# A two-layer graph network on one core: context and scores side by side on TensorE, and another order of work on every engine

## The edit

TensorE's steady slot goes from

Wh(t-4), scores(t), half of QK(t), context(t-2), edges(t-4), half of QK(t), output product(t-2), h product(t-5), values(t+2)

to

values(t+1), half of QK(t), context(t-2), scores(t), half of QK(t), edges(t-4), h product(t-5), output product(t-2), Wh(t-3).

So context is followed directly by scores, values are made one slot later and Wh one slot earlier. The other engines take a new order as well, in the ramp, the slots and the drain; no operation is added or left out. Two waits are added (the mask of barred pairs on its adjacency, the turn of the largest weights on the scales), and the SyncE slot takes its four loop counts at its start. Of ramp and drain the diff below shows TensorE's ramp and the first part of TensorE's drain; the rest are moves of calls alone.

```diff
@@ sync
             def load_x_norm(u):
-                    at = u if n.turn is None else n.turn * TURNS + u
+                    at = n(u)
...
             def slot(t):
+
+                for k in (1, 2, 7, -6):
+                    n(t + k)
+                store_y(t - 6)
                 h2_split(t - 3)
                 load_x_res(t + 1)
                 turn_h2(t - 3)
-                store_y(t - 6)
                 h1_split(t + 4)
...
@@ gpsimd
             def slot(t):
-                result(t - 6)
+                probs_low(t - 1, 0)
                 edges_bar(t - 4)
-                probs_low(t - 1, 0)
+                x_and_bias(t - 1)
                 probs_low(t - 1, 1)
                 qk_low_a(t)
-                qk_low_b(t)
                 rstd_1(t + 5)
                 rstd_2(t - 2)
+                result(t - 5)
+                qk_low_b(t)
                 probs_over_sum(t, 0)
-                x_and_bias(t - 1)
                 probs_over_sum(t, 1)
...
@@ tensor
             def turn_largest(j):
-
                 pe.wait_ge(largest_part, (3, 4, 5, 6, 7)[j])
+                if j >= 1:
+
+                    pe.wait_ge(scales_made, j)
...
                 project_qk(-2, 0, qk_a_psum, qk_a_made)
-                wo_bv()
                 turn_largest(2)
...
                 project_qk(2, 0, qk_a_psum, qk_a_made)
+                wo_bv()
+                project_qk(2, 2, qk_b_psum, qk_b_made)
+                context(0, h_of=-1)
+                scores(2)
                 values(3, edges_of=-1)
-                scores(2)
-                context(0, h_of=-1)
-                project_qk(2, 2, qk_b_psum, qk_b_made)
-                values(4, edges_of=-1)
                 o_product(0)
 
             def slot(t):
-                wh_product(t - 4)
+                values(t + 1, edges_of=t - 5)
+                pair_turned(t)
+                project_qk(t, 0, qk_a_psum, qk_a_made)
+                context(t - 2, h_of=t - 6)
                 scores(t)
-                pair_turned(t)
                 project_qk(t, 2, qk_b_psum, qk_b_made)
-                context(t - 2, h_of=t - 6)
                 edges(t - 4, values_of=t + 1)
-                project_qk(t, 0, qk_a_psum, qk_a_made)
+                h_product(t - 5, context_of=t - 2)
                 o_product(t - 2)
-                h_product(t - 5, context_of=t - 2)
-                values(t + 2, edges_of=t - 4)
+                wh_product(t - 3)
 
             def drain():
-                wh_product(B - 8)
+                values(B - 3, edges_of=B - 9)
+                pair_turned(B - 4)
+                project_qk(B - 4, 2, qk_b_psum, qk_b_made)
+                context(B - 6, h_of=B - 10)
+                edges(B - 8, values_of=B - 3)
                 scores(B - 4)
-                pair_turned(B - 4)
                 project_qk(B - 4, 0, qk_a_psum, qk_a_made)
...
@@ scalar
             def slot(t):
-                wh_high(t - 4)
-                norm_1(t + 4)
-                norm_2(t - 3)
-                norm_2_high(t - 3)
+                norm_1_high(t + 4)
+                att_high(t - 5)
                 context_high(t - 2)
-                att_high(t - 5)
-                norm_1_high(t + 4)
+                evacuate_qk(t, 0, qk_a_psum, qk_a_lo_made, qk_a_made)
                 probs_high(t - 1, 0)
                 edges_relu(t - 4)
+                evacuate_qk(t, 2, qk_b_psum, qk_b_lo_made, qk_b_made)
+                h_relu(t - 5)
                 probs_high(t - 1, 1)
-                evacuate_qk(t, 2, qk_b_psum, qk_b_lo_made, qk_b_made)
-                evacuate_qk(t, 0, qk_a_psum, qk_a_lo_made, qk_a_made)
+                h_exp(t - 5)
                 scores_exp(t)
-                h_relu(t - 5)
+                edges_exp(t - 4)
+                wh_high(t - 3)
+                norm_1(t + 5)
                 values_high(t + 2)
-                h_exp(t - 5)
-                edges_exp(t - 4)
+                norm_2(t - 2)
+                norm_2_high(t - 2)
...
@@ vector
             def barred_pairs(u):
                 if has(u):
+                    dve.wait_ge(adj_in[u % TURNS], n(16 * (u // TURNS + 1), 16))
...
             def slot(t):
-                shifted(t + 4, 0, rstd1, shift1, h1_made)
+                row_inverse(t - 1)
+                shifted(t - 3, 1, rstd2, shift2, h2_made)
                 times_a(t - 4, 0)
-                shifted(t - 3, 1, rstd2, shift2, h2_made)
-                times_a(t - 4, 1)
-                att_inverse(t - 5)
-                scores_mask(t)
                 norm_1_stats(t + 5)
                 norm_1_stats_done(t + 5)
+                values_low(t + 1)
+                wh_low(t - 4)
+                h2_low(t - 3)
+                times_a(t - 4, 1)
                 context_low(t - 2)
-                h2_low(t - 3)
                 att_low(t - 5)
+                high_part(t, 0, qk_a_made, qk_a_hi_made)
                 h1_low(t + 4)
+                scores_mask(t)
                 scores_max(t)
                 edges_leaky(t - 4)
-                wh_low(t - 4)
+                edges_max(t - 4)
                 residual(t - 2)
-                high_part(t, 0, qk_a_made, qk_a_hi_made)
-                barred_pairs(t)
-                high_part(t, 2, qk_b_made, qk_b_hi_made)
                 variance(t + 5, 0, aggr1, var1)
                 norm_2_stats(t - 2)
                 norm_2_stats_done(t - 2)
-                edges_max(t - 4)
-                row_inverse(t)
+                barred_pairs(t)
+                high_part(t, 2, qk_b_made, qk_b_hi_made)
                 variance(t - 2, 1, aggr2, var2)
-                values_low(t + 2)
                 elu_and_x(t - 5)
+                shifted(t + 5, 0, rstd1, shift1, h1_made)
+                att_inverse(t - 4)
...
```

More of the change, by code:

```diff
@@ L390, in ramp @@
                 turn_h1(1)
+                load_x_res(0)
                 x_norm_used(0)
                 load_x_norm(4)
-                load_adj(1)
                 load_w(3)
+                load_x_res(1)
                 h1_split(2)
                 turn_h1(2)
-                load_adj(2)
+                x_norm_used(1)
+                load_x_norm(5)
+                load_x_res(2)
                 h1_split(3)
                 turn_h1(3)
[L400 to L404, removed]
+                load_adj(1)
+                load_w(4)
                 x_norm_used(2)
                 load_x_norm(6)
-                load_w(4)
+                load_adj(2)
+                load_x_res(3)
+                load_adj(3)
+                x_norm_used(3)
+                load_x_norm(7)
+                adj_used(0)
+                load_adj(4)
+                x_norm_used(4)
+                load_x_norm(8)
                 h1_split(4)
@@ L449, in drain @@
                 store_y(B - 10)
+                probs_split(B - 5)
+                turn_probs(B - 5)
                 x_res_used(B - 7)
                 load_x_res(B - 3)
-                probs_split(B - 5)
-                turn_probs(B - 5)
+                store_y(B - 9)
+                x_res_used(B - 6)
+                load_x_res(B - 2)
                 adj_used(B - 6)
                 load_adj(B - 2)
+                h2_split(B - 6)
+                turn_h2(B - 6)
                 adj_used(B - 5)
                 load_adj(B - 1)
[L458 to L462, removed]
                 probs_split(B - 4)
                 turn_probs(B - 4)
+                x_res_used(B - 5)
+                load_x_res(B - 1)
                 h2_split(B - 5)
@@ L468, in drain @@
                 turn_probs(B - 3)
+                store_y(B - 8)
                 h2_split(B - 4)
@@ L582, in ramp @@
                 rstd_1(5)
+                qk_low_b(0)
                 qk_low_a(0)
-                qk_low_b(0)
+                rstd_1(6)
                 probs_over_sum(0, 0)
@@ L595, in ramp @@
                 probs_low(1, 0)
+                x_and_bias(0)
                 probs_low(1, 1)
+                qk_low_b(2)
                 rstd_1(7)
+                rstd_2(0)
                 qk_low_a(2)
-                x_and_bias(1)
-                rstd_2(0)
                 probs_over_sum(2, 0)
                 probs_over_sum(2, 1)
-                qk_low_b(2)
+                x_and_bias(1)
             def slot(t):
-                result(t - 6)
+                probs_low(t - 1, 0)
                 edges_bar(t - 4)
-                probs_low(t - 1, 0)
+                x_and_bias(t - 1)
                 probs_low(t - 1, 1)
                 qk_low_a(t)
-                qk_low_b(t)
                 rstd_1(t + 5)
                 rstd_2(t - 2)
+                result(t - 5)
+                qk_low_b(t)
                 probs_over_sum(t, 0)
-                x_and_bias(t - 1)
                 probs_over_sum(t, 1)
             def drain():
+                probs_low(B - 5, 0)
+                probs_low(B - 5, 1)
                 x_and_bias(B - 5)
-                result(B - 10)
```

(224 more changed lines are left out.)

131 lines of the change are left out of this document (49 added, 82 removed).

## What the kernel has to compute

```python
# x: (128, 128, 512), adj: (128, 128, 128)
h = jnp.maximum(_layernorm(x), 0.0)
q, k, v = (proj(Wq, bq), proj(Wk, bk), proj(Wv, bv))        # of h; 8 heads of 64
scores = jnp.einsum('bhqd,bhkd->bhqk', q, k) * SCALE
attn = softmax(scores * (adj + adj)[:, None], axis=-1)
ctx = jnp.einsum('bhqk,bhkd->bhqd', attn, v)
x = x + einsum('bse,fe->bsf', ctx, Wo) + bo

h = jnp.maximum(_layernorm(x), 0.0)
Wh = jnp.einsum('bsi,io->bso', h, W)
e = leaky_relu(Wh @ a[:512] + swapaxes(Wh @ a[512:], 1, 2), 0.2)
attention = softmax(where(adj > 0.5, e, -9e15), axis=1)
x = x + elu(jnp.einsum('bst,bto->bso', attention, Wh))
```

## Where the time went without the edit

| what | before |
|---|---|
| time, median of 3 runs | 2052.6 us (2052.18 to 2053.35) |
| profiled execution, its own time / its span | 2052.2 us / 2050.4 us |
| TensorE matmuls busy | 2008.6 us (98%) |
| VectorE, ScalarE, GpSimd busy | 83%, 78%, 70% |
| chain of waits | TensorE 97%, VectorE 1%, DMA 1% |
| granted TensorE clock, mean | 0.996 of full speed |

### Profiler output for the unedited kernel

One profiled execution on the slowest core, in us unless ns is written; L12 is line 12 of the kernel. 1 busy time (PEld: TensorE's weight loads), 2 busy tenths in 40 slices (PEclk: granted clock), 3 DMA queues, 4 the chain that ended last, 5 costly groups with the idle time before them and its releaser, 6 DMA issues.

```text
span 2050.4 us, 54225 instructions
## 1 busy us (share of the span) xinstructions
PE 2008.6 (98%) x17423; PEld 1266.3 (62%) x17423; DVE 1703.5 (83%) x4152; ACT 1607.2 (78%) x4491; POOL 1434.0 (70%) x1416
## 2 busy tenths in 40 slices
PE   6999999999999999999999999999999999999995
PEld 4666666666666666666666666666666666666652
DVE  8888888888888888888888888888888888888886
ACT  5778877877887787788788778778877877887775
POOL 2767776776777677677767767776776777677674
PEclk9999999999999999999999999999999999999998
DMA  6545554554554455455445555544554554555553
GB/s 201 127 112 126 138 121 116 138 131 115 130 134 120 116 138 130 115 131 135 118 118 138 128 115 131 137 116 118 136 129 115 133 136 115 120 137 127 107 106 88
DMA packets 611642, 258.30 MB, mean 126 GB/s; under 512 B 545040, under 2 KB 561424, under 8 KB 610960
## 3 DMA queue, kind: packets, MB, share of 16 engines
q1 hardware_dynamic: 611600, 257.78, 52.9%
HBM read 89.92 MB, written 33.55 MB: 60 GB/s over the span
## 4 chain that ended last, share of the span: by engine, by line
PE 97%; DVE 1%; DMA 1%; ACT 0%; issue 0%; POOL 0%; POOLq 0%; SPq 0%; DVEq 0%
PE ps_qk_b L698 6%; PE ps_qk_b L699 5%; PE ps_qk_b L701 5%; PE ps_qk_a L698 5%; PE ps_qk_a L699 5%; PE ps_qk_a L701 5%; PE ps_v_edge L698 5%; PE ps_o L698 5%; PE ps_v_edge L701 5%; PE ps_v_edge L699 5%; PE ps_o L699 5%; PE ps_o L701 5%; PE ps_whh L698 5%; PE ps_whh L701 5%; PE ps_whh L699 5%; PE ps_scores L740 5%
## 5 line engine op out<-in xcount | busy, mean ns | idle before, releaser
L510 POOL TENSOR_TENSOR qk_lo<-qk,qk_hi 128x512 f16<-128x512 f32 x256 | 323.0, 1281 | 175.4 <-DVE qk_hi L1300 175.3
L990 ACT ACTIVATE probs<-probs,neg_max 128x128 f32<-128x128 f32 x1024 | 396.5, 408 | 0.8 <-DVE neg_max L1350 0.8
L547 POOL TENSOR_TENSOR edge_relu<-edge_relu,barred 128x128 f32<-128x128 f32 x128 | 116.1, 907 | 389.8 <-ACT edge_relu L948 389.7
L1330 DVE CUSTOM_DVE_ANT_0 scrap<-ps_whh,a_row,undo 128x512 f32<-128x512 f32 x256 | 191.3, 747 | 137.7 <-ACT wh_hi L1006 137.7
L554 POOL TENSOR_TENSOR p_parts<-probs,p_parts 128x512 f16<-128x512 f32 x256 | 292.7, 1161 | 7.0 <-ACT p_parts L1015 7.0
L539 POOL TENSOR_TENSOR probs<-probs,row_inv_scaled 128x512 f32<-128x512 f32 x256 | 266.5, 1042 | 1.5 <-DVE row_inv_scaled L1407 1.5
L990 ACT ACTIVATION_READ_ACCUMULATOR probs<-probs,neg_max 128x1 f32 x1024 | 213.1, 208 | 0.0
L698 PE MATMUL ps_o<-woT_lo,ctxT_hi 128*128 128x512 f16 x512 | 195.1, 381 | 3.6 <-DVE ctxT_lo L1292 3.6
L698 PE MATMUL ps_whh<-w1T_lo,h2T 128*128 128x512 f16 x512 | 194.1, 379 | 2.3 <-DMA h2T<-h_parts 2.3
L699 PE MATMUL ps_o<-woT_hi,ctxT_lo 128*128 128x512 f16 x512 | 195.1, 381 | 0.0
L698 PE MATMUL ps_v_edge<-wvT_lo,h1T 128*128 128x512 f16 x512 | 194.1, 379 | 0.0
(11 more groups left out here) (129 smaller groups left out, 6201.0 us busy)
## 6 DMA issues: line engine op xcount, KB each, us to landing
x_norm<-in_x SPq DMA_DIRECT2D x128, 256.0 KB, 3.0
x_res<-in_x SPq DMA_DIRECT2D x128, 256.0 KB, 2.8
out<-y SPq DMA_DIRECT2D x128, 256.0 KB, 2.6
adj_sb<-in_adj SPq DMA_DIRECT2D x128, 128.0 KB, 2.7
h1T<-h_parts SPq DMA_TRANSPOSE x128, 3.4
pT<-p_parts SPq DMA_TRANSPOSE x128, 4.5
h2T<-h_parts SPq DMA_TRANSPOSE x128, 3.5
w_raw<-in_WkT SPq DMA_DIRECT2D x1, 1024.0 KB, 5.7
```

The lines of the kernel that those rows point to most:

```text
L510: nc.gpsimd.tensor_tensor(qk_lo[at], qk[:, f0:f0 + 2], qk_hi[at], ALU.subtract).then_inc(done, 1)
L990: ins = nc.scalar.activation(probs[:, u % 2, h], probs[:, u % 2, h], ACT.Exp, bias=neg_max[:, u % 2, h:h + 1], accum_out=row_sum[:, u % 2, ...
L1330: nc.vector.tensor_tensor_reduce(out=scrap[:], in0=ps_wh[:], in1=a_row[:, half], scale=(undo[:, 3:4], undo[:, 6:7])[half], scalar=0.0, op0 ...
```

## Expected

The prediction took TensorE's row of matmuls to bound the kernel. Saving 0.15 us a slot over 121 slots made 18 us, less 2 us for small new waits, giving 2036 us, between 2030 and 2050.

## On the chip

The edit saved 0.77% of the run time.

| what | before | after |
|---|---|---|
| time, median of 4 runs each | 2052.39 us (2051.44 to 2053.35) | 2036.96 us (2033.86 to 2038.7) |
| ratio after / before | | 0.9923, 95% interval 0.9906 to 0.994 |
| profiled execution: time / span | 2052.2 / 2050.4 us | 2038.7 / 2036.9 us |
| TensorE busy | 2008.6 us | 1992.2 us |
| VectorE, ScalarE, GpSimd busy | 83%, 78%, 70% | 86%, 78%, 69% |

The change makes the kernel 15.4 us faster. The profiled execution of after is the slowest of its four. From 160 to 1900 us TensorE's granted clock is 1.00 in both profiles, its level of 2.4 GHz, so the clock has no part in what a steady slot gains.

What follows compares the result with a forecast made beforehand.

Steps and rivals of the forecast that it cites:

- TensorE bounds the kernel: Whole kernel: TensorE busy for 98% of the span, 97% of the chain of waits, no listed waits of its own in steady slots.
- A change of form costs about 0.10 us, and a direct one from context to scores no more than one from the full array: TensorE's steady slot: leaving context into the transpose costs about 0.10 us; context-scores change, about 0.09 us, replaces entry from full array.
- The transpose itself is 0.05 us shorter between full-array matmuls: Edges transpose in TensorE's steady slot: 0.11 us between full-array matmuls, 0.05 us more straight behind context.
- The ramp keeps its first 20 us, the drain its chain of latencies, and 2 us go to small new waits: Ramp and drain: no gain given to weight-load waits or the latency chain; 2 us taken off for small new waits.
- The way to the other side, a wait for the Wh product of 0.3 us a slot: Weights-times-h2 product, about 13 us behind output product instead of 19: 0.3 us wait would give 2071 us; slower had chance 0.15.

## Afterwards

### Why the prediction was right, and where a step missed

The prediction was 2036 us, between 2030 and 2050; measured were 2036.96 us, against 2052.39 us before. The main cause of the gain: TensorE's steady slot is a row of matmuls without a wait, and the new order takes one change of array form out of it and puts the f32 transpose of the edges between full-array matmuls. A slot takes 15.45 us instead of 15.59 us. Over 120 slots, from the scores of graph 3 to those of graph 123, 1869.36 us became 1852.19 us, 17.2 us less.

**TensorE bounds the kernel: held.** It has no wait between 160 and 1900 us in either kernel, and it carries 96% of the chain after, 97% before. When just two calls were moved in TensorE's slot of the kernel before (scores next to context, transpose behind the second half of QK), with every other engine in its old order, the kernel took 2037.88 us at 15.45 us a slot. So the new order on the other engines, and the new distances between stages, are not needed for the gain.

**A change of form costs about 0.10 us, and a direct one from context to scores no more than one from the full array: held.** From the last context pair to the first scores pair it is 0.16 us after, where a pair takes 0.06 us. With scores moved away from context again in the kernel after, the slot grew from 15.45 to 15.55 us and the time to 2049.44 us. The Trainium skill, page "TensorEngine Tiling (Array Packing)", section Tiling Modes, states under Key Properties that changing the tiling mode drains TensorE. By that rule the trace agrees: every change of form in it shows 0.09 to 0.10 us between starts beyond the matmul's own.

**The transpose itself is 0.05 us shorter between full-array matmuls: held, a little too large for the slot.** It takes 0.11 us after, 0.16 us straight behind context before. Put straight behind scores in the kernel after, it took 0.16 us again, but the slot grew by only 0.04 us, since the next projection's first matmul gives back 0.01 us. So the slot's gain is 0.10 us for the change of form and 0.04 us for the transpose, 0.14 us together, where the prediction had 0.15 us: 17 us in all instead of 18 us.

**The ramp keeps its first 20 us, the drain its chain of latencies, and 2 us go to small new waits: this step missed.** The steady slots got no new wait; what came back lies outside them. 17.2 us less in the slots and 15.4 us less by the medians leave 1.7 us (3.7 us in the two profiled executions, 13.5 us apart). Part of it is in the ramp, which the prediction took as unchanged. There TensorE waits 21.2 us for VectorE's work on the weights in the profile after (11.0, 6.9, 2.7 and 0.6 us) against 18.9 us before (9.9, 8.2 and 0.8 us). The first of these waits varies by itself, from 9.8 to 10.6 us in three profiles with the ramp of before and from 10.3 to 11.0 us in three with that of after. From the end of that wait to the first projection it is 10.4 us in each of the former and 10.9 us in each of the latter, and the wait for the low part of Wq, 0.6 to 1.4 us, is in the latter alone. So the ramp's waits are 1.1 to 2.0 us longer in the new order.

That the ramp makes the whole of the 1.7 us is not shown. With just the two calls moved, in the ramp and drain of before, the same 120 slots took 1852.95 us, 16.4 us less, but the median fell by 14.8 us: 1.6 us came back without a new ramp. In that profile TensorE's waits in the drain are 18.8 us, against 16.9 us before and 17.3 us after. The granted clock over the drain, a mix of the levels of 2.4 and 1.2 GHz, was 0.93 before and 0.91 after. How the 1.7 us divides is open, and the four executions of after lie 4.8 us apart. So it is luck that the 2 us taken off come near 1.7 us: the losses lie in the ramp and, at least with the two calls alone, in the drain, where the prediction expected no change.

**The way to the other side, a wait for the Wh product of 0.3 us a slot: did not come.** The prediction feared that the Wh product would come too soon behind the output product of the same graph, and put the distance at 13 us instead of 19 us. The 13 us is misread: from the end of the one to the start of the other it is 18.8 us before and one slot, 15.45 us, after. The DMA between them, which transposes h2, has not come closer to the product either. SyncE's queue and TensorE in a steady slot before, and then after, in order of time:

```profile
1012.83 1.23 SPq L335 DMA_TRANSPOSE h2T<-h_parts  x1
...
1018.68 0.38 PE L698 MATMUL ps_whh<-w1T_lo,h2T 128*128 128x512 f16 x1
```

```profile
1003.23 1.23 SPq L335 DMA_TRANSPOSE h2T<-h_parts  x1
...
1009.63 0.38 PE L702 MATMUL ps_whh<-w1T_lo,h2T 128*128 128x512 f16 x1
```

The DMA issues on the profile's page of after, with the median us from issue to landing:

```profile
h2T<-h_parts SPq DMA_TRANSPOSE x128, 3.5
```

Issue at 1003.23 and 3.5 us make 1006.7, 2.9 us before the product starts at 1009.63. From issue to product it is 6.40 us after, 5.85 us before. But this kind of reversal was real, at another place: when only scores were moved next to context in the kernel before, and the transpose was left behind context, the kernel took 2073.66 us, 21 us more than before. The values then waited about 0.30 us a slot for VectorE to have read the edges, more than a change of form gives.

### What to carry to other kernels

Where TensorE runs without waits, count its changes of array form in a round of the loop: matmuls of a narrow form belong side by side, even where the two forms differ, and a lone f32 transpose belongs between full-array matmuls; starts in order of time show the price of each. Then look at what the move does to the engines that hand buffers back: here the same move of scores gave 15 us with the transpose moved too, and cost 21 us without it.

### What the runs showed of the hardware

A direct change from 128 x 64 to 64 x 128 costs the same 0.10 us as one from either to the full array (0.16 us from start to start, where a pair takes 0.06 us, at a granted clock of 1.00), so the two narrow forms need not be brought to one shape to save a change.

The 0.30 us wait, in the kernel with only the scores moved, goes with something that the steady slots of before do not show. A VectorE subtraction of two tensors in SBUF, 0.68 us there, took 1.64 us where GpSimd was already subtracting when it began. With the transpose moved too, GpSimd began only after it, and it took 0.68 us again (1008.06 behind 1007.95, against 1004.83 ahead of 1005.79). The Trainium skill, page "SBUF — State Buffer", section Who interferes with whom, states that a VectorE instruction with two SBUF inputs contends with a GpSimd instruction that reads SBUF. By that rule the trace agrees, with 1.64 against 0.68 us. The steady slots of the kernel after agree as well: between 160 and 1900 us the same subtraction took 0.81 to 1.00 us in all 113 cases where GpSimd was already at work on an operation of 128 x 512, and 0.68 to 0.69 us in the 112 others. The overlap was not tried apart from the moves; that it made the wait is read from the two kernels side by side, where the slower VectorE work accounts for 1.15 us of 1.17 us.
